# Message-passing layer 0 on 256-row edge tables: register loads, transfer sizes and the packed split's queue

## Chip, cores and metric

One Trainium2 chip, one core. The metric is the device time in microseconds of one execution, taken as the median of several runs.

## What is computed

The reference is a graph network of two layers with residual layer norms, on 3125 nodes of 32 features and 100000 edges of 16 bond features; the edges are sorted by destination. Only layer 0's message is touched:

```python
edge_mats = (bond_features @ kernel + bias).reshape(e, d, d)      # per edge a 32 x 32 matrix
neighbors = atom_features[pair_indices[:, 1]]                     # the edge's destination node
transformed = jnp.einsum('eij,ej->ei', edge_mats, neighbors)      # the message
return jax.ops.segment_sum(transformed, pair_indices[:, 0], num_segments=n_atoms)
x = _layernorm(x + ...)
```

## The kernel before, in words

A preparation block builds, in DRAM, a table with 17 rows of 32 numbers for each node (edge_table: what each of the 16 bond features, and the constant, contributes for that node) and a number for each edge that says where its destination lies from the first destination of its piece (row_table). A piece is 125 consecutive edges; eight pieces are a **super** of 1000 edges, and 100 supers make the edges. Destinations are sorted, so the rows that one piece needs lie within 256 consecutive rows of edge_table.

The **message stage** (message_stage, the close parts) then runs super by super, on five engines that meet by semaphores. Four slots of buffers are in use in turn, so the loops are written over rounds of four supers (fourfold_loop).

- **SP** (sync_close, L789) issues for each super two transfers of the packed bond features (bonds, L799), one of the destination numbers, sent to all 128 partitions (near, L804), and four of the eight table pieces of 256 rows (table_rows, L785). Where a piece begins in edge_table is known only at run time, so load_rows (L781) first reads four registers, each by its own value_load (L783), and then issues the four transfers. Ahead of the bonds SP waits until the super four before has been spread (spread_done, L796), ahead of near until its products are made (product_done, L802), ahead of the rows until its turns are done (turned_done, L806). In a round's first super it also waits until the packed split of an earlier chunk has been stored (chunk_stored, L793).
- **PE** (tensor_close) waits for the bonds, spreads them over 256 rows in two chunks (L883), turns the super before with its table rows (L892) and sends the one before that (L901). Its order in a super is spread, turn, spread, send, turn. A spread waits until DVE has made the product of the same chunk of the super before.
- **DVE** (vector_close) waits for near and makes the two products of a super (L818), each on 1000 columns.
- **ACT** (scalar_close) copies what was sent and what was turned (L840, L835), loads the other four pieces of the super three ahead (load_rows, the same L783 and L785), and does its share of the packed split (split_bonds).
- The **packed split** takes the bond features of four supers (a chunk of 250 KB on 128 partitions, chunk_whole) apart into a high and a low part, and stores both in bond_parts_dram, from where SP loads the bonds. The first eight supers' parts are made by the preparation block. ACT loads a chunk in a round's first super (L850), makes the high part in the second (L854), POOL subtracts to get the low part (L936), and ACT stores both in the third (L858).

After the message stage come a sum over sources, layer 1 and the norms; the change leaves them alone.

Of the kernel before, what the change touches and what calls it, by code (L numbers as in the profile page):

```python
# [22 lines left out]
F32 = mybir.dt.float32  # L23
# [11 lines left out]
SUPER_GROUPS = 2  # L35
# [44 lines left out]
def gnn_program(nc, x, src_rows, dst_rows, src_cols, dst_cols, bond_rows, edge_kernel, edge_bias, w1_node, w1_edge,  # L80
# [603 lines left out]
    def message_stage():  # L684
# [6 lines left out]
        spread_ps = pb(ctx, name("spread_ps"), [128, SUPER_GROUPS + CHUNKS, BANK])  # L691

        TABLE_SLOTS = 4
        index_loaded = [sem(name(f"index_loaded{i}")) for i in range(TABLE_SLOTS)]
        bond_loaded = [sem(name(f"bond_loaded{i}")) for i in range(TABLE_SLOTS)]
        bond_stored = [sem(name(f"bond_stored{i}")) for i in range(2)]
        bond_cleared = sem(name("bond_cleared"))
        bond_high = sem(name("bond_high"))
# [45 lines left out]
        table_rows = sb(ctx, name("table_rows"), [128, TABLE_SLOTS, PIECES, CLOSE_CHUNKS, D], F32)  # L744
        product = sb(ctx, name("product"), [128, 2, CLOSE_CHUNKS, SUPER], F32)
        near = sb(ctx, name("near"), [128, TABLE_SLOTS, SUPER], I16)
        bonds = sb(ctx, name("bonds"), [128, TABLE_SLOTS, GROUP], F32R)
        chunk_whole = sb(ctx, name("chunk_whole"), [128, CHUNK // BOND_SEGMENTS], F32)
        chunk_high = sb(ctx, name("chunk_high"), [128, CHUNK // BOND_SEGMENTS], F32R)
        chunk_low = sb(ctx, name("chunk_low"), [128, CHUNK // BOND_SEGMENTS], F32R)  # L750
# [5 lines left out]
        high_done = sem(name("high_done"))  # L756
        low_done = sem(name("low_done"))
        chunk_stored = sem(name("chunk_stored"))

        def fourfold_loop(engine, body, first=1, last=1):  # L760

# [16 lines left out]

        SYNC_PIECES, SCALAR_PIECES = range(PIECES // 2), range(PIECES // 2, PIECES)

        def load_rows(engine, s, slot, pieces):  # L781

            first_rows = [engine.value_load(piece_first[0:1, bass.ds(s * PIECES + w, 1)], min_val=0, max_val=(N - 1) * ROW) for w in pieces]  # L783
            for w, row in zip(pieces, first_rows):
                engine.dma_start(table_rows[:, slot, w, :, :], edge_table[bass.ds(row, CLOSE_ROWS), :].rearrange("(p c) d -> p c d", c=CLOSE_CHUNKS)  # L785
                                 ).then_inc(table_loaded[slot], 16)

        def sync_close(sp):
            def body(s, slot):  # L789
                start = s * SUPER if isinstance(s, int) else sp.snap(s * SUPER)  # L790
                second = start + GROUP if isinstance(s, int) else sp.snap(s * SUPER + GROUP)
                if not early(s, EARLY_SUPERS) and slot == 0:
                    sp.wait_ge(chunk_stored, s * (32 // CHUNK_SUPERS) - 32 * (EARLY_SUPERS // CHUNK_SUPERS - 1))  # L793
                    sp.sem_inc(slot_free, 1)
                if not early(s, TABLE_SLOTS):
                    sp.wait_ge(spread_done, s * CLOSE_CHUNKS - (TABLE_SLOTS - 1) * CLOSE_CHUNKS)  # L796
                    sp.sem_inc(slot_free, 1)
                for k, at in enumerate((start, second)):
                    sp.dma_start(bonds[k * HALF_ROWS:k * HALF_ROWS + SPLIT * BOND, slot, :].bitcast(F32), bond_parts_dram[:, bass.ds(at, GROUP)]  # L799
                                 ).then_inc(bond_loaded[slot], 16)  # L800
                if not early(s, TABLE_SLOTS):
                    sp.wait_ge(product_done, s * CLOSE_CHUNKS - (TABLE_SLOTS - 1) * CLOSE_CHUNKS)  # L802
                    sp.sem_inc(slot_free, 1)
                sp.dma_start(near[:, slot, :], row_table[ROWS_DST_NEAR:ROWS_DST_NEAR + 1, bass.ds(start, SUPER)].partition_broadcast(128)).then_inc(index_loaded[slot], 16)  # L804
                if not early(s, TABLE_SLOTS):
                    sp.wait_ge(turned_done, s * CLOSE_CHUNKS - (TABLE_SLOTS - 1) * CLOSE_CHUNKS)  # L806
                    sp.sem_inc(slot_free, 1)
                load_rows(sp, s, slot, SYNC_PIECES)

            fourfold_loop(sp, body, first=EARLY_SUPERS // TABLE_SLOTS)  # L810

        def vector_close(dve):
            def body(s, slot):
                dve.wait_ge(index_loaded[slot], rounds(s, slot) * 16)
                for c in range(CLOSE_CHUNKS):
                    dve.wait_ge(spread_done, s * CLOSE_CHUNKS + c + 1)
                    by_group = lambda a: a.rearrange("p (k e) -> p k e", e=GROUP)
                    nc.vector.scalar_tensor_tensor(out=by_group(product[:, slot % 2, c, :]), in0=by_group(near[:, slot, :]), scalar=close_node[:, c:c + 1],  # L818
                                                   in1=spread_ps[:, SUPER_GROUPS * c:SUPER_GROUPS * (c + 1), 0:GROUP],
                                                   op0=ALU.is_equal, op1=ALU.mult).then_inc(product_done, 1)  # L820

            fourfold_loop(dve, body)
# [9 lines left out]
        def scalar_close(act):  # L832
# [9 lines left out]

            def split_bonds(s, slot):

                by_segment = lambda a: a.rearrange("b (s c) -> s b c", s=BOND_SEGMENTS)
                count = s // CHUNK_SUPERS if isinstance(s, int) else (s - slot) // CHUNK_SUPERS
                start = EARLY_SUPERS * SUPER + count * CHUNK
                if slot == 0:
                    wait(act, low_done, count)
                    act.dma_start(chunk_whole[:, :], by_segment(bond_rows[:, bass.ds(start, CHUNK)])).then_inc(chunk_loaded, 16)  # L850
                elif slot == 1:
                    act.wait_ge(chunk_loaded, count * 16 + 16)
                    wait(act, chunk_stored, count * 32)
                    nc.scalar.activation(chunk_high[:, :], chunk_whole[:, :], ACT.Copy).then_inc(high_done, 1)  # L854
                elif slot == 2:
                    act.wait_ge(low_done, count + 1)
                    for part, of in ((bond_parts_dram[0:BOND, :], chunk_high), (bond_parts_dram[BOND:, :], chunk_low)):
                        act.dma_start(by_segment(part[:, bass.ds(start, CHUNK)]), of[:, :].bitcast(F32)).then_inc(chunk_stored, 16)  # L858

            def body(s, slot):  # L860
                if not early(s, 2):
                    copy_sent(s - 2, slot)
                if not early(s, 1):
                    copy_turned(s - 1, slot - 1)
                if not (isinstance(s, int) and (s < 1 or s - 1 + TABLE_SLOTS >= SUPERS)):
                    load_rows(act, s - 1 + TABLE_SLOTS, (slot - 1) % TABLE_SLOTS, SCALAR_PIECES)
                if not (isinstance(s, int) and s >= BOND_CHUNKS * CHUNK_SUPERS):
                    split_bonds(s, slot)

            for s in range(TABLE_SLOTS):  # L870
                load_rows(act, s, s, SCALAR_PIECES)
            fourfold_loop(act, body, last=EARLY_SUPERS // TABLE_SLOTS)
            copy_sent(SUPERS - 2, 0)
            copy_turned(SUPERS - 1, 1)
            copy_sent(SUPERS - 1, 1)
            act.wait_ge(chunk_stored, 32 * BOND_CHUNKS)

        def tensor_close(pe):
            def spread(s, slot, c):

                for k in range(SUPER_GROUPS):
                    rows = slice(k * HALF_ROWS, k * HALF_ROWS + BOND_ROWS)
                    last = nc.tensor.matmul(spread_ps[:, SUPER_GROUPS * c + k, 0:GROUP], spread_close_sb[rows, c, :], bonds[rows, slot, :],  # L883
                                            start=True, stop=True)
                last.then_inc(spread_done, 1)

# [15 lines left out]
                last.then_inc(send_done, 1)  # L902

            def body(s, slot):
                pe.wait_ge(bond_loaded[slot], rounds(s, slot) * 16 * SUPER_GROUPS)
                for c in range(CLOSE_CHUNKS):
                    if not early(s, 1):
                        pe.wait_ge(product_done, s * CLOSE_CHUNKS - CLOSE_CHUNKS + c + 1)
                    spread(s, slot, c)
                    if c == 1 and not early(s, 2):  # L910
                        send(s - 2, slot)
                    if not early(s, 1):
                        before = (slot - 1) % TABLE_SLOTS
                        if c == 0:
                            pe.wait_ge(table_loaded[before], rounds(s - 1, before) * 16 * PIECES)
                        turn(s - 1, before, c)
# [11 lines left out]
        def pool_close(pool):  # L928
            for k in range(SUPER_GROUPS):
                at = k * HALF_ROWS + SPLIT * BOND  # L930
                nc.gpsimd.memset(bonds[at:at + 1, :, :].bitcast(F32), 1.0).then_inc(ones_set, 1)

            def low(i):
                pool.wait_ge(high_done, i + 1)
                wait(pool, chunk_stored, i * 32)
                nc.gpsimd.tensor_tensor(chunk_low[:, :], chunk_whole[:, :], chunk_high[:, :], ALU.subtract).then_inc(low_done, 1)  # L936

            low(0)
            with pool.Fori(1, BOND_CHUNKS) as i:
                low(i)  # L940

        far_sync, far_vector, far_scalar, far_tensor, far_pool = far

# [851 lines left out]
```

## Time and profile before

| | us |
|---|---|
| median of 3 runs | 2224.12 (2223.99 to 2225.99) |
| the profiled execution's own time | 2221.28 |
| its span, from first to last instruction | 2219.5 |
| message stage, first to last matmul | 88.56 to 798.03 |
| granted TensorE clock, mean over the span | 0.959 of full speed |

Times in the rows below are microseconds from the span's start. PE is TensorE's matmuls, PEld its weight loads, DVE VectorE, ACT ScalarE, POOL GpSimd; SPq and ACTq are the sequencers of SyncE and ScalarE, which issue transfers and read registers. A row of the timeline merges like instructions that follow each other (x4), and its last bracket says how long the engine was idle before and what ended that.

### The profile page before, as it was taken

To read this page: it belongs to the slowest core of one execution; us is meant where nothing else is said; L and a number is where in the kernel's file an instruction comes from. 1 tells how busy PE (TensorE), PEld (TensorE's weight loads), DVE (VectorE), ACT (ScalarE), POOL (GpSimd) and SP (SyncE) were. 2 spreads that over 40 slices of the span, in tenths; PEclk is the share of its full clock that TensorE was granted. 3 is DMA by queue.
4 is the path that set the end of the run, shared out by engine and by line. 5 is a ranking of instruction groups with operands and counts; after the bars stand their busy time and mean duration, and the time that the engine had idled before them with its cause. 6 is when DMAs were issued, how large, how long until landed. Compare 5 with 4: busy or idle time off the path is not lost. (4 is left out here: it accounts for less than half of the span.)

```text
span 2219.5 us, 43200 instructions
## 1 busy us (share of the span) xinstructions
PE 1737.6 (78%) x11550; PEld 1350.1 (61%) x11551; DVE 1403.8 (63%) x1644; ACT 1104.5 (50%) x1632; POOL 571.3 (26%) x444
## 2 busy tenths in 40 slices
PE   3265655555655679999999999599999999999775
PEld 2133333333333359999999999466666666666564
DVE  3133333333333369999999998377777777777685
ACT  3011111111111149999999999166666666666662
POOL 1000000000000000000000000388888888888200
PEclk9999999999999999999999999699999999999855
DMA  8455444444444410000000000244444444344100
GB/s 213 118 129 122 113 116 119 115 117 115 113 117 115 109 29 0 0 0 0 0 0 0 0 0 0 60 96 91 96 91 97 98 91 97 92 98 92 22 0 8
DMA packets 212141, 160.48 MB, mean 72 GB/s; under 512 B 155019, under 2 KB 199253, under 8 KB 211974
## 3 DMA queue, kind: packets, MB, share of 16 engines
q1 hardware_dynamic: 122638, 112.20, 20.2%
q10 hardware_dynamic: 70264, 37.76, 7.0%
q0 software_dynamic: 19200, 10.07, 3.3%
q8 instruction: 16, 0.26, 0.1%
q14 instruction: 23, 0.19, 0.0%
HBM read 137.27 MB, written 22.19 MB: 72 GB/s over the span
## 5 line engine op out<-in xcount | busy, mean ns | idle before, releaser
L1125 PE MATMUL src_sums_ps<-src_place,src_masked 125*128 125x400 f32 x3200 | 582.3, 344 | 5.7 <-DVE src_place L1086 5.7
L1125 PEld LDWEIGHTS src_sums_ps<-src_place,src_masked 125*128 125x128 f32 x3200 | 581.9, 188 | 6.5 <-DVE src_masked L1079 6.4
L1369 POOL DMA_INDIRECT node_rows_m<-hidden_table,src_id_m x400 | 526.6, 1316 | 121.8 <-issue 115.7
L818 DVE SCALAR_TENSOR_TENSOR product_m<-near_m,close_node,spread_ps_m 128x1000 f32<-128x1000 int16 x200 | 245.6, 1254 | 476.3 <-DMA near_m<-row_table 282.8
L1390 DVE TENSOR_SCALAR pick_m<-index_m,node_id 128x1000 fp32r<-128x1000 int16 x550 | 424.4, 823 | 186.9 <-PE gather_ps_m L1521 174.6
L883 PE MATMUL spread_ps_m<-bonds_m,spread_close_sb 33*128 33x500 f32 x400 | 156.7, 770 | 330.2 <-DMA bonds_m<-bond_parts_dram 280.3
L1521 PE MATMUL gather_ps_m<-pick_m,pair_parts 128*128 128x500 f32 x1300 | 391.9, 417 | 8.6 <-DVE pick_m L1390 8.6
L1047 ACT ACTIVATE src_place<-node_iota,src_quarter_col 125x800 fp32r<-125x800 int16 x300 | 287.8, 960 | 54.0 <-PE src_sums_ps L1125 53.8
L883 PEld LDWEIGHTS spread_ps_m<-bonds_m,spread_close_sb 33*128 33x128 f32 x400 | 61.8, 284 | 407.0 <-issue 323.5
L1086 DVE TENSOR_SCALAR src_place<-node_iota,src_quarter_col 125x800 fp32r<-125x800 int16 x500 | 299.0, 632 | 10.2 <-PE src_sums_ps L1125 3.0
L840 ACT ACTIVATE messages<-spread_ps_m 125x256 f32 (+1 forms) x100 | 38.2, 382 | 495.2 <-issue 261.4
L1521 PEld LDWEIGHTS gather_ps_m<-pick_m,pair_parts 128*128 128x128 f32 x1300 | 225.3, 192 | 96.2 <-issue 32.5
L1053 ACT ACTIVATE src_place<-src_place 125x800 fp32r<-125x800 f32 x300 | 247.5, 857 | 0.0
L1079 DVE TENSOR_TENSOR src_masked<-src_parts,src_quarter_mask 125x2048 fp32r<-125x2048 f32 x100 | 228.6, 2286 | 0.1
L936 POOL TENSOR_TENSOR chunk_low_m<-chunk_whole_m,chunk_high_m 128x500 fp32r<-128x500 f32 x23 | 29.1, 1263 | 616.1 <-ACT chunk_high_m L854 616.1
L1412 ACT ACTIVATE hidden_m<-hidden_ps_m,b_sb 48x500 f32<-48x500 f32 x200 | 134.0, 670 | 84.5 <-PE hidden_ps_m L1483 45.9
L1194 POOL MEMSET src_w_blocks<- 128x192 f32 x1 | 0.3, 263 | 657.5 <-POOLq L1036 657.5
L1492 PE MATMUL hidden_ps_m<-identity_sb,node_rows_m 125*48 125x125 f32 x800 | 106.5, 277 | 44.8 <-DMA node_rows_m<-hidden_table,src_id_m 44.8
L1492 PEld LDWEIGHTS hidden_ps_m<-identity_sb,node_rows_m 125*48 125x48 f32 x800 | 81.1, 123 | 83.6 <-DMA node_rows_m<-hidden_table,src_id_m 63.1
L1402 ACT ACTIVATE pick_m<-index_m,node_id 128x1000 fp32r<-128x1000 int16 x100 | 112.3, 1123 | 9.1 <-DMA index_m<-row_table 7.5
L892 PE MATMUL turned_ps_m<-product_m,table_rows_m 128*32 128x125 f32 x1600 | 106.2, 415 | 0.0
L892 PE MATMUL send_ps_m<-product_m,table_rows_m 128*32 128x125 f32 x1600 | 106.0, 415 | 0.0
(142 smaller groups left out, 1469.1 us busy)
## 6 DMA issues: line engine op xcount, KB each, us to landing
near_m<-row_table SPq DMA_DIRECT2D x100, 250.0 KB, 3.4
table_rows_m<-edge_table ACTq DMA_DIRECT2D x400, 32.0 KB, 1.8
table_rows_m<-edge_table SPq DMA_DIRECT2D x400, 32.0 KB, 1.8
bonds_m<-bond_parts_dram SPq DMA_DIRECT2D x200, 62.5 KB, 1.9
index_m<-row_table SPq DMA_DIRECT2D x50, 250.0 KB
bond_m<-bond_parts_dram SPq DMA_DIRECT2D x100, 125.0 KB
bond_m<-bond_parts_dram SPq DMA_DIRECT2D x200, 62.5 KB
mask_m<-half_table SPq DMA_DIRECT2D x100, 125.0 KB
```

What stands on the lines that cost most here:

```text
L818: nc.vector.scalar_tensor_tensor(out=by_group(product[:, slot % 2, c, :]), in0=by_group(near[:, slot, :]), scalar=close_node[:, c:c + 1], ...
L883: last = nc.tensor.matmul(spread_ps[:, SUPER_GROUPS * c + k, 0:GROUP], spread_close_sb[rows, c, :], bonds[rows, slot, :], start=True, stop ...
L892: last = nc.tensor.matmul(to[w * D:(w + 1) * D, j * PIECE:(j + 1) * PIECE], table_rows[:, slot, q, c, :], product[:, slot % 2, c, q * PIEC ...
L1047: nc.scalar.activation(place[:, t, :], node_iota[:, 0:QUARTER_NODES], ACT.Abs, bias=src_quarter_col[:, bass.ds(s * BATCH + t, 1)], scale=- ...
L1053: nc.scalar.activation(made, made, ACT.Relu, bias=1.0, scale=-1.0).then_inc(act_placed, 1)
L1079: nc.vector.tensor_tensor(masked[:, slot % SLOTS, :, :, :], parts[:, slot % 2, :, :].unsqueeze(2).to_broadcast(shape), quarter_mask[:, bas ...
L1086: nc.vector.tensor_scalar(place[:, t, :], node_iota[:, 0:QUARTER_NODES], src_quarter_col[:, bass.ds(s * BATCH + t, 1)], None, ALU.is_equal ...
L1125: last = nc.tensor.matmul(sums_ps[:, a, b, 0:HALF_QUARTER], masked[:, slot, t, 2 * a:2 * a + 2, :].rearrange("p q c -> p (q c)"), place[:, ...
L1369: pool.indirect_dma_start(node_rows[:, slot, t, :], None, hidden_table, bass.IndirectOffsetOnAxis(src_id[:, at:at + 1], 0)).then_inc(rows_ ...
L1390: nc.vector.tensor_scalar(pick[:, pick_slot(h), :], index[:, slot, :], node_id[:, h:h + 1], None, ALU.is_equal).then_inc(pick_ready, 1)
L1492: last = nc.tensor.matmul(hidden_ps[0:HID, k, t * EDGE_TILE:(t + 1) * EDGE_TILE], node_rows[:, slot, k * GROUP_TILES + t, :], identity_sb[ ...
L1521: last = nc.tensor.matmul(gather_ps[:, slot * SUPER_GROUPS + k, 0:GROUP], pair_parts[:, h, :, :, :].rearrange("p a s d -> p (a s d)"), pic ...
```

## The change

1. load_rows reads the four registers of a queue and a super with one load of four neighbouring numbers, without the bounds check of each (values_load_multi_w_load_instructions in place of four value_load).
2. SP asks for the bonds and for near once for two supers: each of the two bond transfers and the near transfer brings both supers' share, twice as large. One wait stands ahead of them, for the products of the super three before; the wait for the spread is gone. There are two pairs of slots, each with one semaphore.
3. The packed split's three transfers move from ACT's queue to POOL's, where they run one after the other with the subtraction: load a chunk, wait for ACT's high part, subtract, store both parts, wait until both are stored, load the next chunk. ACT keeps the high part alone, and its wait at the end for the last store is gone.

```diff
-        def load_rows(engine, s, slot, pieces):
-            first_rows = [engine.value_load(piece_first[0:1, bass.ds(s * PIECES + w, 1)], min_val=0, max_val=(N - 1) * ROW) for w in pieces]
+        def load_rows(engine, queue, s, slot, pieces):
+            _, first_rows = nc.values_load_multi_w_load_instructions(
+                piece_first[0:1, bass.ds(s * PIECES + pieces.start, len(pieces))], engines=[queue], min_val=0, max_val=(N - 1) * ROW,
+                skip_runtime_bounds_check_because="a dst is below N")
...
-            def body(s, slot):
+            def edges(s, pair):
...
-                if not early(s, EARLY_SUPERS) and slot == 0:
+                if not early(s, EARLY_SUPERS) and pair == 0:
                     sp.wait_ge(chunk_stored, s * (32 // CHUNK_SUPERS) - 32 * (EARLY_SUPERS // CHUNK_SUPERS - 1))
                     sp.sem_inc(slot_free, 1)
                 if not early(s, TABLE_SLOTS):
-                    sp.wait_ge(spread_done, s * CLOSE_CHUNKS - (TABLE_SLOTS - 1) * CLOSE_CHUNKS)
+                    sp.wait_ge(product_done, s * CLOSE_CHUNKS - (TABLE_SLOTS - 2) * CLOSE_CHUNKS)
...
+                parts = bond_parts_dram[:, bass.ds(start, 2 * SUPER)].rearrange("b (s k e) -> b k s e", s=2, k=SUPER_GROUPS)
+                for k in range(SUPER_GROUPS):
+                    sp.dma_start(bonds[k * HALF_ROWS:k * HALF_ROWS + SPLIT * BOND, pair, :, :].bitcast(F32), parts[:, k, :, :]).then_inc(bond_loaded[pair], 16)
+                sp.dma_start(near[:, pair * 2:pair * 2 + 2, :], row_table[ROWS_DST_NEAR:ROWS_DST_NEAR + 1, bass.ds(start, 2 * SUPER)].partition_broadcast(128)
+                             ).then_inc(index_loaded[pair], 16)
+
+            def body(s, slot):
+                if slot % 2 == 0:
+                    edges(s, slot // 2)
                 if not early(s, TABLE_SLOTS):
                     sp.wait_ge(turned_done, s * CLOSE_CHUNKS - (TABLE_SLOTS - 1) * CLOSE_CHUNKS)
                     sp.sem_inc(slot_free, 1)
-                load_rows(sp, s, slot, SYNC_PIECES)
+                load_rows(sp, mybir.EngineType.SP, s, slot, SYNC_PIECES)
...
-                if slot == 0:
-                    wait(act, low_done, count)
-                    act.dma_start(chunk_whole[:, :], by_segment(bond_rows[:, bass.ds(start, CHUNK)])).then_inc(chunk_loaded, 16)
-                elif slot == 1:
+                if slot == 1:
                     act.wait_ge(chunk_loaded, count * 16 + 16)
                     wait(act, chunk_stored, count * 32)
                     nc.scalar.activation(chunk_high[:, :], chunk_whole[:, :], ACT.Copy).then_inc(high_done, 1)
-                elif slot == 2:
-                    act.wait_ge(low_done, count + 1)
-                    for part, of in ((bond_parts_dram[0:BOND, :], chunk_high), (bond_parts_dram[BOND:, :], chunk_low)):
-                        act.dma_start(by_segment(part[:, bass.ds(start, CHUNK)]), of[:, :].bitcast(F32)).then_inc(chunk_stored, 16)
...
+            def load(i):
+                start = EARLY_SUPERS * SUPER + i * CHUNK
+                pool.dma_start(chunk_whole[:, :], by_segment(bond_rows[:, bass.ds(start, CHUNK)])).then_inc(chunk_loaded, 16)
+
+            def split(i):
+                start = EARLY_SUPERS * SUPER + i * CHUNK
                 pool.wait_ge(high_done, i + 1)
-                wait(pool, chunk_stored, i * 32)
                 nc.gpsimd.tensor_tensor(chunk_low[:, :], chunk_whole[:, :], chunk_high[:, :], ALU.subtract).then_inc(low_done, 1)
+                pool.wait_ge(low_done, i + 1)
+                pool.sem_inc(chunk_ready, 1)
+                for part, of in ((bond_parts_dram[0:BOND, :], chunk_high), (bond_parts_dram[BOND:, :], chunk_low)):
+                    pool.dma_start(by_segment(part[:, bass.ds(start, CHUNK)]), of[:, :].bitcast(F32)).then_inc(chunk_stored, 16)
+                pool.wait_ge(chunk_stored, i * 32 + 32)
+                pool.sem_inc(chunk_free, 1)
+
+            load(0)
+            split(0)
             with pool.Fori(1, BOND_CHUNKS) as i:
-                low(i)
+                load(i)
+                split(i)
```

PE's and DVE's waits for bonds and near go to the pair's semaphore, and PE reads the bonds of the super's half of the pair.

## Rows read from the trace of the kernel before

**Rows 1.** Stages: window, length, busy per engine, PE clock, DMA share, GB/s

```profile
0.00:55.00 55.00, 20.38 (x100) 16.57 (x101) 21.41 (x38) 20.25 (x30) 7.11 (x15) 1.00 0.81 214
130.00:740.00 610.00, 357.75 (x3238) 195.59 (x3230) 208.71 (x170) 71.63 (x192) 27.79 (x22) 1.00 0.49 117
```

**Rows 2.** Who waited for whom, 130 to 740 us: total us, times, longest

```profile
PE spread_ps_m L883 <- DMA bonds_m<-bond_parts_dram: 248.9, 81, 5.8
...
DVE product_m L818 <- DMA near_m<-row_table: 227.0, 55, 7.1
```

**Rows 3.** Timeline of SP's queue, one round of four supers

```profile
400.62 0.85 SPq L799 DMA_DIRECT2D bonds_m<-bond_parts_dram  x2
401.71 0.35 SPq L804 DMA_DIRECT2D near_m<-row_table  x1
404.90 1.90 SPq L785 DMA_DIRECT2D table_rows_m<-edge_table  x4
407.15 0.85 SPq L799 DMA_DIRECT2D bonds_m<-bond_parts_dram  x2
...
418.10 1.93 SPq L785 DMA_DIRECT2D table_rows_m<-edge_table  x4
420.90 0.96 SPq L799 DMA_DIRECT2D bonds_m<-bond_parts_dram  x2
422.11 0.36 SPq L804 DMA_DIRECT2D near_m<-row_table  x1
427.49 1.91 SPq L785 DMA_DIRECT2D table_rows_m<-edge_table  x4
429.75 0.85 SPq L799 DMA_DIRECT2D bonds_m<-bond_parts_dram  x2
```

**Rows 4.** Timeline of PE, the same round

```profile
416.18 0.79 PE L883 MATMUL spread_ps_m<-bonds_m,spread_close_sb 33*128 33x500 f32 x2 [0.51 <-DMA bonds_m<-bond_parts_dram]
...
419.32 1.06 PE L892 MATMUL turned_ps_m<-product_m,table_rows_m 128*32 128x125 f32 x16
```

**Rows 5.** L783's loads on SP, 130 to 740 us: ns min/median/max

```profile
L783 SPq TENSOR_LOAD <-piece_first x338: 262/267/1901, 130.2 to 736.6; - x169
```

**Rows 6.** Timeline of ACT and its queue, the same round

```profile
400.83 0.38 ACT L840 ACTIVATE messages<-spread_ps_m 125x256 f32 x1 [6.33 <-issue]
...
403.56 1.94 ACTq L785 DMA_DIRECT2D table_rows_m<-edge_table  x4
...
420.47 1.16 ACTq L858 DMA_DIRECT2D bond_parts_dram<-chunk_high_m  x1
```

**Rows 7.** DMA issues, 130 to 740 us: KB each, median us to landing

```profile
near_m<-row_table SPq DMA_DIRECT2D x84, 250.0 KB, 3.5
...
bonds_m<-bond_parts_dram SPq DMA_DIRECT2D x168, 62.5 KB, 1.9
```

**Rows 8.** Timeline of ACT's queue, the stage's first chunk load

```profile
102.04 1.25 ACTq L850 DMA_DIRECT2D chunk_whole_m<-bond_rows  x1
...
107.88 0.62 ACT L854 ACTIVATE chunk_high_m<-chunk_whole_m 128x500 fp32r<-128x500 f32 x1 [4.16 <-DMA chunk_whole_m<-bond_rows]
```

**Rows 9.** Stretches after the chunk stores of 420.47, columns as in rows 1

```profile
426.00:427.00 1.00, 1.00 (x14) 0.54 (x17) 0.00 (x0) 0.00 (x0) 0.00 (x0) 1.00 0.48 182
427.00:428.00 1.00, 1.00 (x14) 0.38 (x6) 0.42 (x1) 0.00 (x0) 0.00 (x0) 1.00 0.01 2
```

**Rows 10.** POOL's groups, whole span: busy us, mean ns, idle before

```profile
L1369 POOL DMA_INDIRECT node_rows_m<-hidden_table,src_id_m x400 | 526.6, 1316 | 121.8 <-issue 115.7 <-PE hidden_ps_m L1483 6.1
L936 POOL TENSOR_TENSOR chunk_low_m<-chunk_whole_m,chunk_high_m 128x500 fp32r<-128x500 f32 x23 | 29.1, 1263 | 616.1 <-ACT chunk_high_m L854 616.1
```

**Rows 11.** Timeline of PE at both ends of the message stage

```profile
88.56 1.20 PE L883 MATMUL spread_ps_m<-bonds_m,spread_close_sb 33*128 33x500 f32 x4 [49.76 <-POOL bonds_m L931]
...
797.24 0.79 PE L901 MATMUL spread_ps_m<-identity_sb,turned_m 128*125 128x128 f32 x2 [0.50 <-ACT turned_m L835]
```

**Rows 12.** Groups by line, 130 to 740 us, columns as in rows 10

```profile
L818 DVE SCALAR_TENSOR_TENSOR product_m<-near_m,close_node,spread_ps_m 128x1000 f32<-128x1000 int16 x170 | 208.9, 1254 | 402.7 <-DMA near_m<-row_table 227.0 <-PE spread_ps_m L883 175.6
```

More of the change, by code:

```diff
@@ L693, in message_stage @@
         TABLE_SLOTS = 4
-        index_loaded = [sem(name(f"index_loaded{i}")) for i in range(TABLE_SLOTS)]
-        bond_loaded = [sem(name(f"bond_loaded{i}")) for i in range(TABLE_SLOTS)]
+        index_loaded = [sem(name(f"index_loaded{i}")) for i in range(2)]
+        bond_loaded = [sem(name(f"bond_loaded{i}")) for i in range(2)]
         bond_stored = [sem(name(f"bond_stored{i}")) for i in range(2)]
@@ L746, in message_stage @@
         near = sb(ctx, name("near"), [128, TABLE_SLOTS, SUPER], I16)
-        bonds = sb(ctx, name("bonds"), [128, TABLE_SLOTS, GROUP], F32R)
+        PAIR_SLOTS = TABLE_SLOTS // 2
+        bonds = sb(ctx, name("bonds"), [128, PAIR_SLOTS, 2, GROUP], F32R)
         chunk_whole = sb(ctx, name("chunk_whole"), [128, CHUNK // BOND_SEGMENTS], F32)
@@ L758, in message_stage @@
         chunk_stored = sem(name("chunk_stored"))
+        chunk_ready = sem(name("chunk_ready"))
+        chunk_free = sem(name("chunk_free"))
         def fourfold_loop(engine, body, first=1, last=1):
@@ L788, in sync_close @@
         def sync_close(sp):
-            def body(s, slot):
+            def edges(s, pair):
                 start = s * SUPER if isinstance(s, int) else sp.snap(s * SUPER)
-                second = start + GROUP if isinstance(s, int) else sp.snap(s * SUPER + GROUP)
-                if not early(s, EARLY_SUPERS) and slot == 0:
+                if not early(s, EARLY_SUPERS) and pair == 0:
                     sp.wait_ge(chunk_stored, s * (32 // CHUNK_SUPERS) - 32 * (EARLY_SUPERS // CHUNK_SUPERS - 1))
@@ L795, in body @@
                 if not early(s, TABLE_SLOTS):
-                    sp.wait_ge(spread_done, s * CLOSE_CHUNKS - (TABLE_SLOTS - 1) * CLOSE_CHUNKS)
+                    sp.wait_ge(product_done, s * CLOSE_CHUNKS - (TABLE_SLOTS - 2) * CLOSE_CHUNKS)
                     sp.sem_inc(slot_free, 1)
[L798 to L804, printed above, removed]
+                parts = bond_parts_dram[:, bass.ds(start, 2 * SUPER)].rearrange("b (s k e) -> b k s e", s=2, k=SUPER_GROUPS)
[6 more added lines that the diff above has]
+                    edges(s, slot // 2)
                 if not early(s, TABLE_SLOTS):
@@ L813, in body @@
             def body(s, slot):
-                dve.wait_ge(index_loaded[slot], rounds(s, slot) * 16)
+                dve.wait_ge(index_loaded[slot // 2], rounds(s, slot) * 16)
                 for c in range(CLOSE_CHUNKS):
@@ L843, in split_bonds @@
             def split_bonds(s, slot):
-                by_segment = lambda a: a.rearrange("b (s c) -> s b c", s=BOND_SEGMENTS)
                 count = s // CHUNK_SUPERS if isinstance(s, int) else (s - slot) // CHUNK_SUPERS
-                start = EARLY_SUPERS * SUPER + count * CHUNK
-                if slot == 0:
-                    wait(act, low_done, count)
-                    act.dma_start(chunk_whole[:, :], by_segment(bond_rows[:, bass.ds(start, CHUNK)])).then_inc(chunk_loaded, 16)
-                elif slot == 1:
+                if slot == 1:
                     act.wait_ge(chunk_loaded, count * 16 + 16)
@@ L865, in body @@
                 if not (isinstance(s, int) and (s < 1 or s - 1 + TABLE_SLOTS >= SUPERS)):
-                    load_rows(act, s - 1 + TABLE_SLOTS, (slot - 1) % TABLE_SLOTS, SCALAR_PIECES)
+                    load_rows(act, mybir.EngineType.Activation, s - 1 + TABLE_SLOTS, (slot - 1) % TABLE_SLOTS, SCALAR_PIECES)
                 if not (isinstance(s, int) and s >= BOND_CHUNKS * CHUNK_SUPERS):
@@ L870, in scalar_close @@
             for s in range(TABLE_SLOTS):
-                load_rows(act, s, s, SCALAR_PIECES)
+                load_rows(act, mybir.EngineType.Activation, s, s, SCALAR_PIECES)
             fourfold_loop(act, body, last=EARLY_SUPERS // TABLE_SLOTS)
@@ L875, in scalar_close @@
             copy_sent(SUPERS - 1, 1)
-            act.wait_ge(chunk_stored, 32 * BOND_CHUNKS)
         def tensor_close(pe):
@@ L882, in spread @@
                     rows = slice(k * HALF_ROWS, k * HALF_ROWS + BOND_ROWS)
-                    last = nc.tensor.matmul(spread_ps[:, SUPER_GROUPS * c + k, 0:GROUP], spread_close_sb[rows, c, :], bonds[rows, slot, :],
+                    last = nc.tensor.matmul(spread_ps[:, SUPER_GROUPS * c + k, 0:GROUP], spread_close_sb[rows, c, :], bonds[rows, slot // 2, slot % 2, :],
                                             start=True, stop=True)
@@ L904, in body @@
             def body(s, slot):
-                pe.wait_ge(bond_loaded[slot], rounds(s, slot) * 16 * SUPER_GROUPS)
+                pe.wait_ge(bond_loaded[slot // 2], rounds(s, slot) * 16 * SUPER_GROUPS)
                 for c in range(CLOSE_CHUNKS):
@@ L930, in pool_close @@
                 at = k * HALF_ROWS + SPLIT * BOND
-                nc.gpsimd.memset(bonds[at:at + 1, :, :].bitcast(F32), 1.0).then_inc(ones_set, 1)
-            def low(i):
+                nc.gpsimd.memset(bonds[at:at + 1, :, :, :].bitcast(F32), 1.0).then_inc(ones_set, 1)
+            by_segment = lambda a: a.rearrange("b (s c) -> s b c", s=BOND_SEGMENTS)
+            def load(i):
[3 more added lines that the diff above has]
+                start = EARLY_SUPERS * SUPER + i * CHUNK
                 pool.wait_ge(high_done, i + 1)
-                wait(pool, chunk_stored, i * 32)
                 nc.gpsimd.tensor_tensor(chunk_low[:, :], chunk_whole[:, :], chunk_high[:, :], ALU.subtract).then_inc(low_done, 1)
-            low(0)
+                pool.wait_ge(low_done, i + 1)
[6 more added lines that the diff above has]
+            split(0)
             with pool.Fori(1, BOND_CHUNKS) as i:
-                low(i)
+                load(i)
+                split(i)
         far_sync, far_vector, far_scalar, far_tensor, far_pool = far
```

## The prediction

> **What bounds the kernel now.** I read the stages first, then the waits of the message stage, then the queues that feed it. Between 130 and 740 us PE is busy for 358 of 610 us and DVE for 209, at the full clock, with the DMA engines at 0.49 [rows 1]. DVE makes two products in a super, so its 170 products are 85 supers, of 610/85 = 7.18 us. No engine is full, so something makes them wait: PE stood 248.9 us before spreads because bonds had not landed, DVE 227.0 us because near had not [rows 2]. Both come from SP's queue. There SP issues bonds, near and table rows every 6.53 us (400.62 to 407.15) without a pause that its waits would explain: 1.09 us for the bonds, 3.19 from near to the rows, 2.25 for the rows and the next wait [rows 3]. PE needs less: a super that found its bonds ran from 416.18 to 420.38 (419.32 + 1.06), 4.20 us [rows 4]. So **SP's issue time paces the stage**; the bonds are asked for only just before PE wants them.
>
> Of the 3.19 us near's own issue is 0.35 and a semaphore step some 0.2 (an estimate from the 0.35 between the end of the rows at 406.80 and the bonds at 407.15, which holds such a step and the bonds' preparation). The other 2.64 are four register reads of 0.66, in which the load itself is 0.267 and the address and bounds steps are the rest [rows 3, 5].
>
> A round of four supers takes 29.13 us, not 4 x 6.53 = 26.12 [rows 3]. In the round's first super the step before the bonds is 0.87 instead of 0.35, and from near to the rows 5.38 pass instead of 3.19. That is 2.19 more, when the chunk stores have just been issued (420.47) [rows 3, 6]; the longest register load is 1.90 us where the median is 0.267 [rows 5]. I read this as one load held up by 1.6 us beside the stores, and the rest as the same thing in smaller pieces.
>
> **The change, part by part.**
>
> *One load for four registers, SP.* The load was never seen with four registers. Lower bound 0.3 (one bare load), upper 2.64 (as four now). I take 0.66, the price of one step today, to which it is nearest in kind: one instruction, one answer, no bounds checks. The gain is 1.98 us per super.
>
> *Bonds and near for two supers, SP.* A pair now costs 1.09 + (0.35 + 0.2 + 0.66) + 1.90 + (0.35 + 0.66) + 1.90 + 0.2 = 7.31 us: one set of three issues, two sets of rows. The issue of a transfer of twice the size I take as today's, since near's 250 KB and bonds' 62.5 KB cost 0.35 and 0.43 each [rows 3, 7]. That is 3.66 us per super, plus 0.5 and one held load of 1.6 per round (0.5 per super): 4.2.
>
> *ACT.* From the copies to its rows 2.73 us (400.83 to 403.56), then 1.94 of rows, 4.67 in all [rows 6]; three register steps less make it 2.7. Of the split only the 0.62 us high part stays [rows 8]; the load (1.25) and the two stores leave ACT; its last wait, for stores long done, is worth nothing. With a held load per round (0.4) it is at 3.3 per super, under PE.
>
> *New waits on SP.* Bonds and near of a pair wait for the products of the super three before the pair. Behind that wait stand the rows of both supers, and PE's turn waits for them. The products end two PE bodies (8.4 us) or more before PE starts the pair. Bonds land in 1.9 us, near in 3.5 [rows 7]; with twice the bytes near lies between 3.5 and 7.0, so it fits. The rows are used one body later still. Cost zero, covered by those 8.4 us; if near took 10, the pair would wait 1.6, or 0.8 per super.
>
> *The split's transfers on POOL.* They form one chain: load, high, low, two stores, wait, next load. The first chunk's load took 5.84 us from issue to ACT's high part (102.04 to 107.88) [rows 8]. The stores issued at 420.47 ended near 427.0, where the DMA share falls from 0.48 to 0.01, 6.5 us [rows 6, 9]. With high 0.62 and low 1.26 [rows 8, 10], the chain is 14.2 us. POOL's own issue of such a transfer is not in this trace; its nearest row is the indirect transfer at 1.32 us [rows 10], like ACT's 1.25, which I take. ACT's high part of the next round stands behind the chain, and a round at PE's pace is 4 x 4.20 = 16.8 us. So it is hidden, by 2.6 us. That cover is the thinnest here.
>
> *DMA engines.* The bytes stay. 117 GB/s x 7.18 us is 840 KB per super; the first 55 us moved 214 GB/s at share 0.81 [rows 1], which would carry a super in 3.9 us. Just hidden as well.
>
> **Sum.** PE's 4.20 becomes the pace, with ACT at 3.3, DMA 3.9, SP 4.2 on average. SP's uneven round does not vanish fully: the pair with the loop head and the held load takes 7.31 + 0.5 + 1.6 = 9.4 against PE's 8.4, and I charge that 1.0 us per round, 0.25 per super. So **4.45 us per super**. The stage now runs from 88.56 to 798.03 (797.24 + 0.79), 709.5 us [rows 11]; after, 445 + 6 for the first super's larger near and the last turns = 451. That takes 258.5 us off the profiled 2221.28, to 1962.8. The median of the runs shown, 2224.12, is 2.84 longer; I predict for it: **1965.6 us**. The other stages don't contain the changed lines.
>
> **Rivals.** In all, T = 2224.1 - 709.5 + 100P + 6 for a pace of P us per super.
>
> *SP still paces (15%).* If the load grows with its registers, it is 4 x 0.267 = 1.07 us and the step 0.66 + 0.80 = 1.46; a pair is 7.31 + 2 x 0.80 = 8.9, and with the round's 0.5 per super P is 4.95: 2016 us. For it: the four registers lie side by side, but nothing in the rows says that they come in one answer. Against: three quarters of the 2.64 are repeated instructions and waits, which go in either case.
> The Trainium skill's page "Runtime: NRT & Kernel Launch", section "Instruction fetch mechanics", gives some 200 ns per register even for bulk loads; no row here has a bulk load. By it four registers are 0.8 instead of 0.267 us, the step 1.19, and the pace 4.7 (1991 us), not 4.45.
>
> *POOL's chain paces (15%).* If POOL's three transfers are slower than ACT's, the chain passes 16.8 us and ACT, in order, waits at its high part, so copies come late and PE's sends wait. If each of the three waits for one of DVE's products of 1.25 us [rows 12] and the transfers take 1.25 times as long beside more traffic, it is 14.2 + 3.8 + 3.1 = 21 us: P 5.2, 2041 us; with 1.5 times, 24: P 6.0, 2121 us. For it: the cover is 2.6 us. Against: the two measured transfers already ran beside full traffic.
> The Trainium skill's page "SBUF — State Buffer", section "SBUF: two separate sides", says that GpSimd cannot write a transfer's descriptors while VectorE runs an operation in a two-port mode. No run here shows it, and DVE's product reads one operand from PSUM, so I do not expect the lock; with it the chain is this rival's.
>
> *The load is no single load (7%).* If four reads are issued after all, SP's pair is 7.31 + 2 x 1.98 = 11.3, P = 5.6 + 0.5 = 6.1: 2131 us, faster by the halved issues alone.
>
> *Slower (6%).* The same POOL chain, but with transfers 2.5 times as long as ACT's: 12.3 x 2.5 + 1.9 = 33 us per round, P 8.2, 2341 us. It decides from a chain of 28.6 us, 4 x 7.14, on; that is twice the measured transfers. For it only that POOL waits for both stores before the next load, where ACT overlapped them; against it, POOL's indirect transfers issue in 1.32 us [rows 10].
>
> *No change* within 0.2% (4.4 us, about what a measurement of this kernel can tell) needs a chance meeting of gain and loss: 2%.
>
> **How the numbers follow.** The forecast, a pace of 4.2 to 4.7 set by PE (1941 to 1991 us), has 55%. Faster sums 55 + 15 + 15 + 7 = 92%, same 2%, slower 6%. For 8 in 10 the range takes the forecast, SP's rival, and three quarters of POOL's (up to P 5.65): 1938 to 2086 us.
>
> **What would show it.** Right: PE's waits for bonds nearly gone, message stage of about 451 us, PE at 0.9 there, SP's step from near to rows at 1.2 us, DMA share near 0.78, chunk_high never waiting for its chunk. SP's rival: a register load near 1.07 us, PE still waiting for bonds. POOL's rival: ACT's chunk_high waiting for chunk_whole, and the high parts one chain apart. Wrong altogether: a stage of over 650 us.

## The result and the profile after

The changed kernel takes **1930.34 us** (1928.22 to 1931.87 in 4 runs), the kernel before 2225.05 in the same comparison: a ratio of 0.867 (95% interval 0.866 to 0.869). Faster, as forecast, but below the range of 1938 to 2086 and 35 us below the 1965.6. The profiled execution took 1931.87 us, with a span of 1930.3.

The page's slices (forty equal ones of the span, busy share in tenths) show PE full in the message stage, which is now two fifths shorter.

```profile
PE   4099999999799999999999959999999999999674
DMA  8588888888100000000000034444444434443000
```

The stretch from 110 to 490 us, columns as in [rows 1], then who waited for whom in it; [rows 2] had 248.9 and 227.0 us for PE's wait for bonds and DVE's for near, in 610 us.

```profile
110.00:490.00 380.00, 380.00 (x3497) 206.66 (x3496) 230.77 (x184) 82.01 (x206) 67.48 (x88) 1.00 0.83 202
```

```profile
ACT messages L847 <- PE spread_ps_m L898: 192.6, 65, 3.6
DVE product_m L825 <- PE spread_ps_m L880: 149.3, 184, 1.2
...
ACT chunk_high_m L856 <- DMA chunk_whole_m<-bond_rows: 11.7, 5, 2.4
```

PE has no gap in 380 us and waits for no transfer; ACT and DVE wait for PE. The last row is hardly a wait: it counts ACT's engine as idle while its queue issues rows, and in the trace that queue stood at most 0.2 us for a chunk. The 184 products are 92 supers, 4.13 us each. The stage's ends, as in [rows 11]:

```profile
91.14 1.20 PE L880 MATMUL spread_ps_m<-bonds_m,spread_close_sb 33*128 33x500 f32 x4 [52.10 <-DMA bonds_m<-bond_parts_dram]
...
507.73 0.79 PE L898 MATMUL spread_ps_m<-identity_sb,turned_m 128*125 128x128 f32 x2 [0.50 <-ACT turned_m L842]
```

From 91.14 to 508.52 (507.73 + 0.79) the stage lasts 417.4 us instead of 709.5. That is 292.1 of the 294.7 us gained. PE's supers and SP's queue in the middle of it (compare [rows 3, 4]):

```profile
301.51 0.79 PE L880 MATMUL spread_ps_m<-bonds_m,spread_close_sb 33*128 33x500 f32 x2
...
305.65 0.79 PE L880 MATMUL spread_ps_m<-bonds_m,spread_close_sb 33*128 33x500 f32 x2
...
309.78 0.79 PE L880 MATMUL spread_ps_m<-bonds_m,spread_close_sb 33*128 33x500 f32 x2
```

```profile
305.53 1.09 SPq L805 DMA_DIRECT2D bonds_m<-bond_parts_dram  x2
306.80 0.35 SPq L806 DMA_DIRECT2D near_m<-row_table  x1
308.37 4.56 SPq L790 DMA_DIRECT2D table_rows_m<-edge_table  x8
313.92 0.91 SPq L805 DMA_DIRECT2D bonds_m<-bond_parts_dram  x2
315.01 0.36 SPq L806 DMA_DIRECT2D near_m<-row_table  x1
316.10 4.59 SPq L790 DMA_DIRECT2D table_rows_m<-edge_table  x8
322.06 0.90 SPq L805 DMA_DIRECT2D bonds_m<-bond_parts_dram  x2
```

```profile
SPq L802 <- DVE product_m L825: 26.2, 31, 1.2
```

The second pair shown is 8.14 us (313.92 to 322.06), of which 1.37 pass between the rows' end and the bonds, where 0.35 passed before: about 1.0 us is waiting for DVE's products, which in turn wait for PE. The first is 8.39 us (305.53 to 313.92) without that wait; it holds a register load of 0.78 us, and the loop's head follows it. The wait is 26.2 us in the 46 pairs from 110 to 490 us, 0.57 per pair on average. Adding up SP's instructions in the trace from 130 to 480 us, without pauses over 0.25 us, gives 3.84 us of work per super, and 7.12 in the kernel before. The registers, against [rows 5], and the chain on POOL, with the landing times of its transfers:

```profile
L786 SPq TENSOR_LOAD <-piece_first x92: 295/300/1201, 111.6 to 488.7; - x92
```

```profile
302.82 0.61 POOL L943 DMA_DIRECT2D bond_parts_dram<-chunk_high_m  x1 [0.69 <-POOL chunk_low_m L939]
303.43 0.60 POOL L943 DMA_DIRECT2D bond_parts_dram<-chunk_low_m  x1
310.99 0.60 POOL L934 DMA_DIRECT2D chunk_whole_m<-bond_rows  x1 [6.97 <-issue]
317.43 1.24 POOL L939 TENSOR_TENSOR chunk_low_m<-chunk_whole_m,chunk_high_m 128x500 fp32r<-128x500 f32 x1 [5.83 <-ACT chunk_high_m L856]
```

```profile
near_m<-row_table SPq DMA_DIRECT2D x46, 500.0 KB, 4.9
...
chunk_whole_m<-bond_rows POOLq DMA_DIRECT2D x22, 250.0 KB, 4.5
```

Four registers in one load take 0.300 us, one took 0.267.

### The profile page after: what moved, and what is told of

Read it like the earlier page. It is cut to its first block and busy times, and to the rows that moved or that the text cites. A ratio compares the mean times of both kernels' runs of the same rounds, so it can differ in the third digit from the quotient of the medians.

```text
span 1930.3 us, 39962 instructions
## 1 busy us (share of the span) xinstructions
PE 1736.0 (90%) x11550; PEld 1347.2 (70%) x11551; DVE 1407.5 (73%) x1644; ACT 1111.9 (58%) x1632; POOL 611.2 (32%) x513
## 5 line engine op out<-in xcount | busy, mean ns | idle before, releaser
L825 DVE SCALAR_TENSOR_TENSOR product_m<-near_m,close_node,spread_ps_m 128x1000 f32<-128x1000 int16 x200 | 250.9, 1255 | 180.4 <-PE spread_ps_m L880 178.6
L880 PEld LDWEIGHTS spread_ps_m<-bonds_m,spread_close_sb 33*128 33x128 f32 x400 | 57.2, 284 | 129.3 <-issue 93.2
L1427 ACT ACTIVATE turned_m<-turned_ps_m 128x250 f32<-128x250 f32 x100 | 38.1, 381 | 129.2 <-PE turned_ps_m L1470 129.2
```

## The experiments

**The parts alone and in twos.** The theory was that SP's issue time paces the stage. The rivals were that the transfers themselves or ACT's queue pace it. The edits are parts of the diff above.

One load alone (load_rows of the changed kernel, all else as before):

```diff
-            first_rows = [engine.value_load(...) for w in pieces]
+            _, first_rows = nc.values_load_multi_w_load_instructions(...)
```

> The kernel before with the one-load change alone. If SP's issue time paces the stage, its step falls from 6.53 to about 4.43 us (from near to the rows 2.84 us before, 0.73 after), plus 0.5 for the round's head and a held load: P about 4.95, a median near 2017 us, with PE still waiting for bonds. If the gain came from the halved transfers or from the stores leaving ACT's queue, it stays above 2150.

Measured 1984.35 us, ratio 0.892 (0.890 to 0.893). In 110 to 510 us:

```profile
DVE product_m L820 <- DMA near_m<-row_table: 128.6, 58, 3.9
...
PE spread_ps_m L885 <- DMA bonds_m<-bond_parts_dram: 47.4, 39, 2.4
```

SP still paces, at 4.76 us (73.5 supers in 350 us), and the time is 33 us below what I had put. Its step is 4.36 us and once per round its rows are held:

```profile
301.50 0.85 SPq L801 DMA_DIRECT2D bonds_m<-bond_parts_dram  x2
...
305.86 0.85 SPq L801 DMA_DIRECT2D bonds_m<-bond_parts_dram  x2
...
312.71 3.51 SPq L787 DMA_DIRECT2D table_rows_m<-edge_table  x4
```

Pairs alone (sync_close with edges, four loads each):

```diff
+                if slot % 2 == 0:
+                    edges(s, slot // 2)
```

> The kernel before with bonds and near for two supers alone, four loads each, the split on ACT. SP's pair is 7.4 + 4.2 = 11.6 us, 5.8 per super, plus 0.5: P about 6.2, a median near 2140 us. If the transfers' number on the DMA engines counted and not SP's time, it would fall below 2080.

Measured 2149.05, ratio 0.966 (0.964 to 0.968). The number fits, the reason only in part. SP's queue has 6.47 us of work per super, by the count above, and no pause; but PE no longer waits for bonds, it waits for ACT (130 to 480 us), whose four loads, rows, copies and split fill 6.47 us per super as well.

```profile
PEld spread_ps_m L906 <- ACT turned_m L840: 151.4, 54, 3.8
PE spread_ps_m L906 <- ACT turned_m L840: 124.5, 54, 3.3
```

By the same count ACT's queue had 6.67 us per super in the kernel before, right behind SP's 7.12. The split on POOL alone (split_bonds and pool_close of the changed kernel):

```diff
-                    act.dma_start(chunk_whole[:, :], ...)
+                pool.dma_start(chunk_whole[:, :], ...)
```

> The kernel before with the packed split's transfers on GpSimd alone. SP's queue is unchanged, so by the SP theory P stays between 6.9 and 7.1: 2205 to 2226 us. If the stores on ACT's queue held the stage (held register loads, ACT's 3.5 us of issue per round), it falls by over 50 us.

Measured 2212.53, ratio 0.994 (0.993 to 0.996): SP paces as before. One load and pairs, with the split on ACT:

```diff
-            load(0)
-            split(0)
+            low(0)
```

> The changed kernel with the packed split's transfers back on ACT. SP is then at 3.84 us per super, PE at 4.13; ACT is at 2.7 plus some 1.1 for the split plus held loads, about 4.1: by the theory that PE's pace absorbs all below it, 1930 to 1940 us, the same as the changed kernel. If uneven queues add their excess instead of their mean (the step that I charged 0.25 us per super for), ACT's split rounds cost 0.2 to 0.5 us per super: 1950 to 1985 us.

Measured 1984.27, ratio 0.891 (0.889 to 0.894), no better than one load alone. The number is at the top of the second forecast. SP is idle at times now (3.92 us of work in 4.76), and ACT paces (110 to 510 us):

```profile
ACT chunk_high_m L861 <- DMA chunk_whole_m<-bond_rows: 93.4, 21, 5.3
PEld spread_ps_m L908 <- ACT turned_m L842: 88.8, 84, 2.8
...
PE spread_ps_m L908 <- ACT turned_m L842: 47.8, 59, 2.3
```

Neither theory had this: ACT issues the chunk's load one super before its high part needs it, and must wait in every round until it lands. Of the 4.4 us of the row (93.4/21) ACT's queue still issues four rows in about 2; in the other 2.2 it stands. With them its 4.23 us of work per super becomes 4.76. One load and POOL, without pairs:

```diff
-                if slot % 2 == 0:
-                    edges(s, slot // 2)
```

> One load and the split on POOL, without the pairs (bonds and near per super as before). In the run with one load alone two queues came out near 4.65 us per super: SP with 4.36 plus its round's head and held load, and ACT with the split. If SP paced it, this stays at 1965 to 1985 us; if ACT did, it falls to the changed kernel's 1930 to 1945.

Measured 1989.17, ratio 0.894 (0.892 to 0.895), just above the first forecast: SP paces (4.79 us of work per super, no pause), PE waits for bonds again (45.0 us in 130 to 480). Pairs and POOL, with four single loads:

```diff
-            _, first_rows = nc.values_load_multi_w_load_instructions(...)
+            first_rows = [engine.value_load(...) for w in pieces]
```

> The changed kernel with four single loads again. SP's pair is 7.4 + 4.2 = 11.6 us and paces: P about 6.2, 2125 to 2150 us, no better than the pairs alone (2149) but for some 12 us that the split on GpSimd gave alone. If the gain of the split on GpSimd (54 us beside one load and pairs) came independently of what SP does, it falls to about 2095.

Measured 2125.80, ratio 0.955 (0.953 to 0.957); PE waits for bonds (109.9 us), SP has 6.18 us of work per super.

The six and the changed kernel fit one reading: **two queues, SP and ACT, each had to come under PE**. One load brings SP to 4.76 us, and ACT, with its wait for the chunk, to the same; then pairs relieve SP and POOL relieves ACT, and either alone leaves the other as the pace. Together they give 54 us more.

**POOL's chain.** Lengthened by two subtractions:

```diff
+                for k in range(2):
+                    nc.gpsimd.tensor_tensor(spare[:, k, :], chunk_whole[:, :], chunk_high[:, :], ALU.subtract)
```

> The changed kernel with two more subtractions per chunk into a spare tile on POOL (2.5 us in the chain of load, high, low and stores). The chain measures 15.4 us in the changed kernel against a round of 16.5; with 2.5 more it is 17.9 and should pace the round: P 4.48, 1955 to 1968 us, with ACT's chunk_high waiting for chunk_whole each time. If the chain has the cover of 2.6 us that I gave it, or more: no change, 1928 to 1936 us.

Measured 1967.69, ratio 0.885 (0.884 to 0.886). The chain paces, by this row of 130 to 480 us:

```profile
ACT chunk_high_m L857 <- DMA chunk_whole_m<-bond_rows: 126.8, 19, 8.4
```

Its cover in the changed kernel is thus well under 2.5 us per round: the time grew by 37.35 us, 1.6 in each of 23 rounds, so that some 0.9 of the 2.5 was covered (an estimate, since the transfers' own times moved too). Then PE was shortened by one transpose of a super's two; half of the messages are stale:

```diff
-                for j in range(2):
+                for j in range(2 if isinstance(s, int) else 1):
```

> The changed kernel, in which the loop's supers send one half of their messages instead of both (one transpose of two left out, 0.36 us of PE per super, so that half of the messages are stale). PE falls to 3.77 us per super. If PE alone holds the pace now, the next are SP at 3.84 and POOL's chain at 15.4/4 = 3.85: 1903 to 1908 us. If the DMA engines (share 0.83 at 202 GB/s) are just as near, it stays above 1915.

Measured 1927.06, ratio 0.866 (0.863 to 0.868), above the 1903 to 1908 of PE's pace. PE has gaps (330.62 of 350 us busy), and the same wait appears:

```profile
ACT chunk_high_m L856 <- DMA chunk_whole_m<-bond_rows: 105.3, 21, 7.7
PE spread_ps_m L898 <- ACT turned_m L842: 19.1, 16, 3.3
```

From the high part to the landing of the next load, the trace has 16.7 us per round here on average, against 15.3 in the changed kernel: the load lands in 5.4 us instead of 4.5 (medians), and the stores take longer too. SP's queue has few pauses either (4.12 us of work in 4.17), with the same instructions as in the changed kernel; but PE waited 0.2 us for bonds, so it did not set the pace.

To tell the chain from the DMA engines, the next load was issued ahead of the stores, first alone, then with the half send:

```diff
+                if not last:
+                    load(i + 1)
                 for part, of in ((bond_parts_dram[0:BOND, :], chunk_high), ...):
```

> The changed kernel, in which POOL issues the next chunk's load right after the subtraction, ahead of the two stores, so that load and stores overlap as they did on ACT. The chain shrinks from 15.4 to some 10 to 11 us per round. PE has no gap in the changed kernel, so there is nothing to win: 1927 to 1933 us; ACT's waits of chunk_high for chunk_whole (11.7 us in 110 to 490) go to zero. If POOL's chain already cost something, 1922 us or less.

Measured 1930.18, ratio 0.869 (0.867 to 0.871): the row of chunk_high and chunk_whole is gone, and nothing is won, since PE was full. The run also tries SP's uneven round, though it was not made for that. In it 5 of the 21 pairs with the held load and the loop's head from 130 to 480 us took 9.4 to 9.6 us, the pairs between them about 7.1, and PE had no gap:

```profile
287.96 0.85 SPq L805 DMA_DIRECT2D bonds_m<-bond_parts_dram  x2
...
297.49 0.86 SPq L805 DMA_DIRECT2D bonds_m<-bond_parts_dram  x2
...
304.74 0.85 SPq L805 DMA_DIRECT2D bonds_m<-bond_parts_dram  x2
```

```profile
130.00:480.00 350.00, 350.00 (x3229) 190.45 (x3228) 212.41 (x170) 77.50 (x191) 63.83 (x83) 1.00 0.79 202
```

> As e13, and the loop's supers send one half of their messages (one transpose of two left out, half of the messages are stale), as in e10. In e10 the stage stayed at 4.14 us per super. If POOL's chain held it there (16.4 us from one high part to the next in its trace), P falls to SP's 3.84 to 3.9: 1902 to 1912 us. If the DMA engines (share 0.85, 201 GB/s in e10) held it, it stays at 1918 to 1930.

Measured 1911.17, ratio 0.860 (0.858 to 0.862). The chain held the stage in the run before, not the DMA engines, which now move more:

```profile
130.00:480.00 350.00, 350.00 (x3302) 182.54 (x3298) 223.28 (x178) 77.06 (x200) 63.76 (x83) 1.00 0.84 209
```

PE is without a gap again at 3.93 us (178 products are 89 supers); leaving out a transpose freed 0.2 us, not the 0.36 I had put (a send takes 0.51 us to the next matmul, where two transposes took 0.72). SP's queue, with 3.92 us of work, is level with it.

**SP's room.** Four runs were meant to lengthen SP's work, to just under PE's super and past it. The first two put an unused load ahead of the rows:

```diff
+                    nc.values_load_multi_w_load_instructions(piece_first[0:1, ...], engines=[mybir.EngineType.SP], ...)
```

> The changed kernel with one more load of four registers, unused, per pair on SP (0.42 us, so 0.21 per super: SP from 3.84 to about 4.05, just under PE's 4.13). If the slots absorb SP's unevenness and only its mean counts: 1928 to 1934 us, as the changed kernel. If the heavy pair of a round adds its excess over PE's 8.27 us, as my prediction charged (7.8 + 0.4 + a held load of 1.2 = 9.4): about 1.1 us per round, 1950 to 1960 us.

> The changed kernel with two more loads of four registers, unused, per super on SP (0.84 us: SP from 3.84 to about 4.68, past PE's 4.13). By the theory that the slowest queue's mean is the pace: P 4.68, 1930 + 92 x 0.55 = 1980, between 1975 and 1992 us, with PE waiting for bonds again. If SP had more room than its issue times show, below 1960.

Measured 1930.43 (ratio 0.868) and 1931.20 (0.868). Neither tells anything: the unused loads are not in the executed program, where SP reads once per super as in the changed kernel. They are two repeats of it. So the next two split the load that is used, on SP in every second super into two of two (shown), and in all supers into four of one:

```diff
+            each = 2 if queue == mybir.EngineType.SP and slot % 2 else len(pieces)
+            for at in range(pieces.start, pieces.stop, each):
```

> The changed kernel, in which SP reads the four registers of every second super with two loads of two instead of one (0.42 us more per pair, 0.21 per super: SP from 3.84 to 4.05, under PE's 4.13). If the slots absorb SP's unevenness and only the mean counts: 1928 to 1934 us, as the changed kernel. If the heavy pair of a round adds its excess over PE's 8.27 us, as my prediction charged (7.8 + 0.4 + a held load of 1.2 = 9.4): about 1.1 us per round, 1950 to 1960 us.

> The changed kernel, in which SP reads the four registers with four loads of one, without bounds checks (3 x 0.39 = 1.17 us more per super: SP from 3.84 to 5.0, past PE's 4.13). If SP's mean is the pace once it is the longest: P 5.0, 1930 + 92 x 0.88 = 2011, between 1995 and 2025 us, with PE waiting for bonds. If SP has more room than its issue times show, below 1970.

Measured 1963.59 (ratio 0.884, 0.882 to 0.887) and 2029.11 (0.913, 0.911 to 0.916). The second is 4 us above its forecast, with 5.14 us of work per super on SP against my 5.0. It also parts the one load's gain: four loads with the bounds checks took 6.18 (pairs and POOL), four without them 5.14, one 3.84. So about 1.0 us per super came from the checks and their address steps, and 1.3 from three loads fewer. The first is above both forecasts, because the edit was dearer than I had thought:

```profile
L789 SPq TENSOR_LOAD <-piece_first x116: 294/472/2371, 131.3 to 478.8; - x116
```

The row counts 38 loads of four with 78 of two; those of two alone have a median of 0.47 us, where one of four takes 0.30, and loads and issues were held up more (the longest 2.37 us). SP's work came to 4.60 us per super without a pause, past PE, and the stage ran at 4.61. It does not test what I meant it for. It does show, with the other runs, that SP's total work is the pace once it is the longest.

## Why the prediction was wrong, and what held

- **What bounds the kernel** held: the stage gained 292 of 295 us, PE's waits for bonds and near vanished, and the runs of the parts put SP's queue first. I had not said that ACT's queue stood close behind (6.67 us per super against 7.12), so that pairs alone gave 75 us and the split's move 12.
- **One load** held: the step from near to the rows, with its wait, is 1.09 us (316.10 less 315.01) against 0.35 + 0.2 + 0.66. The Trainium skill's page "Runtime: NRT & Kernel Launch", section "Instruction fetch mechanics", with 200 ns per register, does not hold for this load, which reads from SBUF: three more registers cost 0.033 us (though a load of two took 0.47, 0.20 more than one). SP's rival falls with it.
- **Pairs** held: 7.31 us forecast, about 7.1 measured (8.14 less 1.0 of waiting); near with 500 KB lands in 4.9 us, within the 8.4 of its lead.
- **POOL's chain** stayed hidden, but by less than I had put, and that is partly luck: I had 14.2 us and a cover of 2.6. From the high part at 300.17 it was 0.7 to the subtraction at 300.88, 1.26 for that, 0.7 to the stores, and the next load issued at 310.99 lands 4.5 us later, near 315.5: 15.3 of a round of 16.5. From the stores' issue to the next load's it was 8.2 us (302.82 to 310.99), where I had counted 6.5; POOL's own issue is 0.60, less than the 1.25. The rival missed by about a microsecond per round, and in three of 22 rounds the chunk landed within 0.14 us of ACT's high part. That VectorE's product kept GpSimd from writing descriptors (the Trainium skill's page "SBUF — State Buffer", section "SBUF: two separate sides") no row shows.
- **The step that failed is the sum's pace**: 4.20 for PE and 0.25 for SP's uneven round. PE's super is 4.13, since I counted to the last matmul's modelled end, where the next super's first one starts 0.07 earlier (301.51, 305.65, 309.78). The charge of 0.25 was nothing, for two reasons. The pair with the held load and the loop's head is not 9.4 us: adding up its instructions in the trace, without the waits, gives 8.3 on average from 130 to 480 us (7.8 to 8.8). Its load was held up by 0.4 us on average and 0.9 at most (1.20 against 0.30), where I had put 1.6. And SP makes up what it loses: the next pair has 7.1 us of work, then waits about 1.0. Even where the long pair took 9.5 us, in the run with the load ahead of the stores, PE had no gap. By these two terms the sum was 7 and 25 us too long, and by 1.6 more at the ends of the stage, which cost 4.4 instead of 6: together 33.6 of the 35.3 us.
- **The range** ended about where PE's pace stood at 4.20, so it left no room below a number read from one row.

## What to carry over

Where a queue's issue time is the pace, add up the work of every queue that feeds the same engine before pricing an edit: relieving one shows only as far as the next. An uneven round of a queue that runs ahead cost nothing here while its total stayed under the engine's and the buffers covered the peak (pairs of 9.5 and 7.1 us against PE's 8.27). A queue's work is not a fixed number: SP's same instructions took 3.84 us per super in the changed kernel, 4.00 with the load ahead of the stores and 4.12 with half the send. Take an engine's step from start to start of the repeated work, not to an instruction's end.

## What the runs showed of the hardware that was not expected

A load of four neighbouring registers took 0.300 us, of one 0.267 to 0.272, of two 0.47; why two are dearer than four is open. On SP register loads and DMA issues were held up to 2.4 us in stretches when the chunk's stores were under way (a register load of 2.37 us, a set of four row issues of 3.51 instead of 1.90). In the changed kernel all 12 of SP's register loads over 0.6 us from 110 to 490 us fell between the stores' issue and landing, 41% of that time; that the stores cause it was not tried, since the bonds depend on them. GpSimd issued a 250 KB transfer in 0.60 us, where ACT needed 1.14 to 1.21 for the chunk's load and first store and 0.62 for the second store.
